# A two-layer image network on one core: next round's rows turned while this round is turned back, and seams of the image convolution moved in wide transfers

## The chip, the cores and the metric

The kernel runs on one core of one Trainium2 chip. It is one launch. The metric is the device time in microseconds of that launch, as the median of several runs; each change is set against the kernel before it, timed on the same chip. Engines: TensorE (PE) multiplies matrices into PSUM, VectorE (DVE), ScalarE (ACT) and GpSimd (POOL) work on tiles, SyncE (SP) issues DMAs. Each engine has one queue of instructions that it takes in order; they wait for each other on semaphores.

## The reference, cut to what matters

The input x is 4 images of 96 channels, 256 x 256, f32. Two layers follow each other; each normalises by groups of channels, computes, and adds its result to its input.

```python
def _L0_conv_ref(x, ...):                     # x here: group-normalised
    dsx = x.reshape(B, C, gh, GS, gw, GS).max(axis=(3, 5))   # 8 x 8 windows, 4096 of them
    ...                                       # each window's three most similar windows, and weights
    xw = ...                                  # windows as (N, 64 positions, C)
    context = jnp.einsum('nk,nkpc->npc', w, xw[sim_index])
    q, k, v = xw @ Wq + bq, context @ Wk + bk, context @ Wv + bv
    lepe = _dwconv3x3(x_img, lepe_w, lepe_b)  # 3 x 3 depthwise, zero-padded inside each 8 x 8 window
    attn = jax.nn.softmax(jnp.einsum('npc,nqc->npq', q, k) * scale, axis=-1)
    out = jnp.einsum('npq,nqc->npc', attn, v) + lepe
    return out @ Wp + bp                      # and back to image layout

def _L1_conv_ref(x, ...):                     # x here: group-normalised
    xz = jnp.einsum('oc,bchw->bohw', in_proj_w, x)
    xc, z = (xz[:, :C], xz[:, C:])
    xc = silu(conv3x3_depthwise(xc) + conv_b) # over the whole 256 x 256 image
    ...                                       # two scans over the 65536 positions, forward and backward
    y = layer_norm(y) * out_norm_w + out_norm_b
    return scale_w * (out_proj_w @ (y * silu(z)))

x = x + _L0_conv_ref(_gn(x), ...)
x = x + _L1_conv_ref(_gn(x), ...)
```

## The kernel before

The stages run one after the other, with a barrier of all engines between them: weights folded (`setup_weights`), statistics and maxima of x (`image_stats`), the similar windows (`top_windows`), the depthwise convolution inside the windows (`window_convs`), attention (`attend`), the input projection (`project_in`), the depthwise convolution over the image (`image_convs`), two scans (`scan_pass`), and normalisation, gate and output (`norm_gate_out`). The change touches `window_convs` and `image_convs`, and moves the loads of six constants.

**`window_convs` (L383 to L552).** The unit of storage is a strip: 8 image rows of one image, 96 channels on 96 partitions x 2048 values (`RT`), 768 KB; it holds 32 windows. There are NT = 128 strips, taken in 16 rounds of Q = 8. A strip of x sits in `l_xr` (8 slots); ScalarE normalises it into `l_xn` (NS = 4 slots, window after window) and stores it to `mid_xg` in HBM, from which a later stage gathers windows. A round has three parts:
- *turned*: TG = 32 units of four TensorE transposes (L527) bring two windows at a time from channels-on-partitions to positions-on-partitions, through `l_pt` in PSUM (2 banks, unit g in bank g % 2); the copy to `l_xt` is VectorE's for even units and ScalarE's for odd ones (L416). A strip (GPR = 4 units) can be turned once ScalarE has normalised it (L452), and ScalarE issues its store (L458) in between, on its own queue.
- *product*: for each of 96 channels one matmul with a 128 x 128 matrix that holds the nine taps for two windows (L539), in 12 groups of 8, through `l_pm`, copied back into `l_xt` by VectorE and ScalarE in turn (L420).
- *turned back*: 32 units of four transposes (L547) into `l_pt`, copied by ScalarE into `l_lc` (L470), projected by one matmul with `wp1` (L512) into `l_pw`, and added by VectorE to the strip of x (L490). GpSimd issues the store of each finished strip to `mid_part` (L501), waits for it and frees the slot; SP, waiting for that, issues the load of the next strip (L431).

The engines' programs are loops over the rounds, so part follows part: the next round's first transpose stands behind this round's last projection in TensorE's queue. `l_pt` serves both transposes.

**`image_convs` (L1175 to L1368).** One channel after another: 256 image rows of 4 images; two loads of 512 KB (L1221) and four stores of 256 KB (L1226) per channel, all issued by SP; TensorE multiplies with banded matrices that cover 64 rows at a time (L1342), so that the rows next to each cut between two such bands (rows 63 and 64, and so on: CUTS = 3 cuts per image) come out wrong. These are the seams: for each group of SEAM = 6 channels (NS = 16 groups) they are computed apart, from 4 rows around each cut (`v_seam_x`, 96 partitions = image, row, channel) by twelve matmuls (L1323) into 48 partitions, then ScalarE (L1367) into `v_seam_u`. Before, GpSimd loads all seam rows at the start: 48 DMAs (L1267), each for one image, one row and one cut, 6 partitions x 16 groups x 256 values; the first seam waits for all of them (L1318). The stores (L1257) are issued by SP after all channels: 24 DMAs of the same form.

## Time and profile before

| | us |
|---|---|
| median of 3 runs (lowest, highest) | 10671.41 (10638.6, 10678.61) |
| the profiled execution: time, span | 10668.65, 10666.9 |
| TensorE busy, of the span | 9018.5 (85%) |
| VectorE busy | 6713.5 (63%) |
| ScalarE busy | 5960.9 (56%) |
| GpSimd busy | 3294.2 (31%) |
| window convolution: first load issued, next stage's first | 785.6, 2553.4 |
| image convolution: first load issued, next stage's first | 6050.9, 6855.4 |

How to read it: the span is one execution, and the sum of a stage's changes comes off it. Busy shares are averages over stages that are bound by different engines, so the rows below are of single stretches. In them a line Lnn is a line of the kernel before; `out<-in` are tiles by their names; "x8" counts instructions that are merged in one row; a bracket holds the idle time of the engine before a row and what ended it. SPq, ACTq and POOLq rows are the queues' own work, DMA issues among them. PEclk is the granted clock of TensorE as a share of 2.4 GHz. A DMA share is the mean busy share of 16 DMA engines.

### The profile page before, as it was taken

How to read it: one execution, taken by the hardware profiler on the slowest of the kernel's cores; microseconds unless marked ns; L12 is line 12 of the kernel's file. 1: busy time of each engine (PE TensorE's matmuls, PEld its weight loads, DVE VectorE, ACT ScalarE, POOL GpSimd, SP SyncE). 2: the span in 40 equal slices, each digit the busy share in tenths (PEclk: the TensorE clock that was granted, in tenths of full speed). 3: DMA queues.
4: the chain of work that ended last, by engine and by line, in shares of the span. 5: the costliest groups of instructions: out<-in, count | busy, mean ns of one | idle time of the engine just before them, and what ended most of it. 6: DMA issues, size and time to landing. Idle time of an engine off the chain costs nothing. (4 is left out here: it accounts for less than half of the span.)

```text
span 10666.9 us, 141682 instructions
## 1 busy us (share of the span) xinstructions
PE 9018.5 (85%) x45522; PEld 4870.8 (46%) x45522; DVE 6713.5 (63%) x7204; ACT 5960.9 (56%) x7223; POOL 3294.2 (31%) x2004
## 2 busy tenths in 40 slices
PE   0477878885888898888899788699998999899999
PEld 0335656564777777777333233233332333333333
DVE  8993433434666666666433233399998999755555
ACT  7734454543555555555233234488886777555555
POOL 0000000001332333332000100177776777544444
PEclk9987878787989999999999899899999999999999
DMA  9606675756777777877799999655546777799999
GB/s 225 157 12 177 165 188 155 193 153 197 234 249 238 248 247 240 252 237 215 255 334 332 251 288 311 213 177 177 177 166 247 263 262 263 230 292 275 279 276 273
DMA packets 994767, 2432.02 MB, mean 228 GB/s; under 512 B 461181, under 2 KB 660893, under 8 KB 834717
## 3 DMA queue, kind: packets, MB, share of 16 engines
q1 hardware_dynamic: 525734, 1919.47, 58.8%
q0 software_dynamic: 73472, 407.44, 11.8%
q10 hardware_dynamic: 395264, 100.67, 4.5%
q8 instruction: 245, 4.01, 0.2%
q14 instruction: 52, 0.43, 0.0%
HBM read 1518.97 MB, written 908.33 MB: 228 GB/s over the span
## 5 line engine op out<-in xcount | busy, mean ns | idle before, releaser
L1618 POOL TENSOR_TENSOR s_db<-s_dl,s_ui 128x1024 f32<-128x1024 f32 x384 | 910.0, 2370 | 827.0 <-DVE s_dl L1656 827.0
L1612 POOL TENSOR_TENSOR s_acc<-s_yt,s_acc 128x1024 f32<-128x1024 f32 x384 | 909.0, 2367 | 501.3 <-DVE s_yt L1651 256.7
L1645 DVE TENSOR_TENSOR_SCAN s_hs<-s_da,s_hs,s_p_b 128x1024 f32<-128x1024 f32 x384 | 900.7, 2346 | 40.2 <-ACT s_da L1561 0.5
L1826 POOL TENSOR_TENSOR o_gt<-o_tn,o_zi 96x1024 f32<-96x1024 f32 x256 | 602.9, 2355 | 840.7 <-DVE o_tn L1809 840.7
L1506 PE MATMUL s_p_c<-s_xd,s_pick 128*128 128x512 f32 x1536 | 753.2, 613 | 16.2
L1506 PE MATMUL s_p_d<-s_xd,s_wdt 128*128 128x512 f32 x1536 | 736.5, 602 | 7.5 <-DVE s_dl L1656 5.8
L795 PE MATMUL d_p_o<-d_at,d_vt 128*96 128x128 f32 x4096 | 575.3, 301 | 192.2 <-DVE d_pr L955 178.6
L1156 DVE TENSOR_SCALAR p_xo<-p_px,p_bcur 96x1024 f32<-96x1024 f32 x256 | 327.6, 1280 | 580.4 <-PE p_pz L1126 545.2
L1807 DVE TENSOR_TENSOR o_tn<-o_p_y,o_rs 96x1024 f32<-96x1024 f32 x256 | 312.4, 1220 | 583.5 <-ACT o_rs L1783 583.5
L1342 PE MATMUL v_pc<-v_xi,v_band 64*64 64x512 f32 x4608 | 520.7, 601 | 169.3 <-issue 113.4
L795 PEld LDWEIGHTS d_p_o<-d_at,d_vt 128*96 128x96 f32 x4096 | 533.0, 184 | 220.9 <-issue 200.7
L1171 ACT ACTIVATE p_zo<-p_pz,p_bcur 96x1024 f32<-96x1024 f32 x256 | 283.4, 1110 | 626.2 <-DMA mid_zs<-p_zo 416.9
L927 DVE SCALAR_TENSOR_TENSOR d_mix<-d_near,nbr_w,d_mix 128x1536 f32<-128x1536 f32 x256 | 489.8, 1913 | 226.5 <-DMA d_near<-mid_xg,d_idx 187.0
L527 PE MATMUL l_pt<-w_ident,l_xn 96*128 96x96 f32 x2048 | 385.0, 364 | 291.8 <-ACT l_xt L416 237.4
L761 PEld LDWEIGHTS d_p_v<-w_wvp,d_cx 96*128 96x128 f32 x4096 | 540.1, 199 | 176.9 <-issue 137.2
L501 POOL DMA_DIRECT2D mid_part<-l_xr x128 | 65.1, 508 | 1726.1 <-DVE l_xr L490 1573.3
L1016 POOL TENSOR_TENSOR d_ex<-d_ex,d_rs 128x512 f32<-128x512 f32 x256 | 288.5, 1127 | 994.3 <-DVE d_rs L968 992.7
L761 PE MATMUL d_p_v<-w_wvp,d_cx 96*128 96x96 f32 x4096 | 563.6, 282 | 29.3 <-ACT d_vt L877 29.3
L490 DVE TENSOR_TENSOR l_xr<-l_pw,l_xr 96x512 f32<-96x512 f32 x512 | 351.5, 687 | 364.2 <-PE l_pw L512 364.2
L741 PE MATMUL d_p_t<-d_xw,d_gcur 96*97 96x512 f32 x1024 | 522.6, 635 | 57.5 <-issue 53.6
L872 ACT ACTIVATE d_tq<-d_p_t,d_gbcur 97x1024 f32<-97x1024 f32 x256 | 285.3, 1114 | 483.6 <-PE d_p_t L741 481.2
L990 POOL DMA_INDIRECT d_near<-mid_xg,d_idx x384 | 473.7, 1233 | 264.8 <-POOL d_idx L978 99.1
(182 smaller groups left out, 19671.3 us busy)
## 6 DMA issues: line engine op xcount, KB each, us to landing
s_ui<-mid_u SPq DMA_DIRECT2D x384, 512.0 KB, 4.4
a_x<-in_x SPq DMA_DIRECT2D x128, 768.0 KB, 9.6
l_xr<-in_x SPq DMA_DIRECT2D x128, 768.0 KB, 7.5
mid_xg<-l_xn ACTq DMA_DIRECT2D x128, 768.0 KB, 7.2
mid_part<-l_xr POOLq DMA_DIRECT2D x128, 768.0 KB, 6.9
d_pr<-mid_part SPq DMA_DIRECT2D x128, 768.0 KB, 5.4
d_xw<-in_x SPq DMA_DIRECT2D x128, 768.0 KB, 5.6
mid_x<-d_pr SPq DMA_DIRECT2D x128, 768.0 KB, 4.6
```

The source lines that it names most:

```text
L527: mm = nc.tensor.transpose(pt[g % 2][:, i * C:(i + 1) * C], xn[:, g // GPR % NS, 2 * pair:2 * pair + 2, :].rearrange("c n s -> c (n s)"), ...
L741: mm = nc.tensor.matmul(p_t[:, h * 512:(h + 1) * 512], gcur[:, (side + k // BODY) % 2, :], row[:, lo:lo + 8], start=True, stop=True)
L761: mm = nc.tensor.matmul(p_v[:, j * C:(j + 1) * C], windows(k, lo, lo + 2, side)[0:C].rearrange("c n s -> c (n s)"), w["wvp"][:], start=Tru ...
L795: mm = nc.tensor.matmul(p_o[:, 2 * j:2 * j + 2, :, :].rearrange("c n r k -> c (n r k)"), vt[:, k % 2, j, :], at[:, k % 2, 2 * j:2 * j + 2, ...
L927: nc.vector.scalar_tensor_tensor(quarter(h), near_in[:, piece(h, j), :], nbr_w[:, t, j:j + 1], quarter(h), ALU.mult, ALU.add).then_inc(sum ...
L990: pool.indirect_dma_start(near_in[:, piece(h, j), :], None, near[:], bass.IndirectOffsetOnAxis(idx[:, h % 2, j:j + 1], 0)).then_inc(got[pi ...
L1342: mm = nc.tensor.matmul(pc[j % 2 * GROUPS + 2 * t + r][64 * h:64 * h + 64], band[lines, j % 2, dx, :], xi[lines, j % SLOTS, t, 2 * h:2 * h ...
L1506: mm = nc.tensor.matmul(to[:, h * MM:(h + 1) * MM], lhs[rows, h, :], xd[rows, s % 2, :], start=True, stop=True)
L1612: nc.gpsimd.tensor_tensor(to, yt[:, g, :], to, ALU.add).then_inc(added, 1)
L1618: nc.gpsimd.tensor_tensor(db[:, m, :], dl[:, m, :], ui[:, ss, gg, :], ALU.mult).then_inc(gained, 1)
L1645: nc.vector.tensor_tensor_scan(hs[:, m % 4, r], da[:, m % 2, r], p_b[:, r], hs[:, (m + 1) % 4, last:last + 1], ALU.mult, ALU.add).then_inc ...
L1826: nc.gpsimd.tensor_tensor(gt[:, kk % 4, :], tn[:, kk % 2, :], zi[:, slot(kk), half(kk)], ALU.mult).then_inc(gated, 1)
```

## The change

- `window_convs`: the loops over rounds are written out. After the product of round j, one loop of TG + LAG = 46 steps turns unit p back (p < 32), projects unit p - 2, and turns unit p - 14 of round j + 1. The forward transposes go through `l_pm` (four banks, `turn_bank`) instead of `l_pt`. Their copies are VectorE's, but for odd units of round 0 and of the last 14 units of a round, which are ScalarE's.
- x has 10 slots instead of 8, and its loads are issued by ScalarE, behind a wait for the slot's store, at the steps in `LOAD_AT`; the next round's strips are normalised at the steps in `NORM_AT`. `l_xn` has 3 slots instead of 4; their stores to `mid_xg` are issued by SP. GpSimd issues the stores to `mid_part` without waiting for each. The scale and bias are read from `gscale` and `gbias` directly.
- `image_convs`: seam rows are loaded per group of channels, 3 DMAs of 96 partitions (channel, image, row) x 256 values, two groups ahead; the seams of a group are stored when they are done, 6 DMAs of 24 partitions, behind a wait for that group's own stores. GpSimd issues both. The seam constants are laid out to match.
- `centre`, `mean`, `wo`, `onwb`, `scale` are loaded in the last stage and `inw` in the projection stage, instead of at the start.

```diff
-    seams = np.stack([np.kron(np.eye(B), np.kron(np.eye(4, k=1 - dy)[:, 1:3], np.eye(SEAM))) for dy in range(3)],
-                     axis=1).astype(np.float32)
+    seams = np.stack([np.einsum("ij,kl,rs->ikrslj", np.eye(SEAM), np.eye(B), np.eye(4, k=1 - dy)[:, 1:3]
+                                ).reshape(SEAM * B * 4, 2 * B * SEAM) for dy in range(3)], axis=1).astype(np.float32)
...
     Q = 8
-    M = GH // Q
-    NS = 4
+    ROUNDS = NT // Q
+    NX_SLOTS = 10
+    NS = 3
     TG = Q * PAIRS // 4
     GPR = TG // Q
     MG = C // 8
+    BEHIND = 2
+    LAG = 14
+    NORM_AT = {2: 0, 6: 1, 18: 2, 22: 3, 26: 4, 30: 5, 34: 6, 39: 7}
+    LOAD_AT = {GPR * q + 11: q for q in range(Q)}
...
+        def on_act(j, g):
+
+            return g % 2 == 1 and (j == 0 or g >= TG - LAG)
...
+        def turn_bank(g):
+
+            first = 4 * (g // 2 % 2)
+            return pm[g % 2][:, first:first + 3, :].rearrange("p c n -> p (c n)")
...
+                for t in range(NT):
+                    sp.wait_ge(xn_ready, t + 1)
+                    sp.dma_start(xg[:, t, :, :], xn[:, t % NS, :, :]).then_inc(xg_out[t % NS], 16)
+                for s in range(NS):
+                    sp.wait_ge(xg_out[s], (NT - s + NS - 1) // NS * 16)
             @block.scalar
+                def load(t):
+                    slot = t % NX_SLOTS
+                    if t >= NX_SLOTS:
+                        act.wait_ge(part_out[slot], t // NX_SLOTS * 16)
+                    nc.scalar.dma_start(xr[:, slot, :], x[:, t // GH, t % GH, :]).then_inc(x_in[slot], 16)
+
+                def normalise(t):
+                    b = t // GH
+                    act.wait_ge(x_in[t % NX_SLOTS], t // NX_SLOTS * 16 + 16)
+
+                    wait(act, xg_out[t % NS], t // NS * 16)
+                    wait(act, turned, (t - NS + 1) * GPR)
+                    nc.scalar.activation(
+                        xn[:, t % NS, :, :].rearrange("c n (r k) -> c n r k", r=GS),
+                        xr[:, t % NX_SLOTS, :].rearrange("c (r n k) -> c n r k", r=GS, k=GS), ACT.Identity,
+                        scale=gscale[:, b:b + 1], bias=gbias[:, b:b + 1]).then_inc(xn_ready, 1)
+
+                def turn_copy(j, g):
+                    if on_act(j, g):
+                        act.wait_ge(turned, j * TG + (g + 1))
+                        turn_out(nc.scalar.copy, g).then_inc(turned_act, 1)
+
+                def back_copy(j, g):
+                    act.wait_ge(back, j * TG + (g + 1))
+                    wait(act, projected, j * TG + (g - 1))
+                    nc.scalar.copy(lc[0:C, g % 2, :], pt[g % 2][0:C, :]).then_inc(back_out, 1)
+
+                for t in range(NX_SLOTS):
+                    load(t)
+                for q in range(Q + 1):
+                    if q < Q:
+                        normalise(q)
+                    if q:
+                        for g in range((q - 1) * GPR, q * GPR):
+                            turn_copy(0, g)
+                act.wait_ge(ones, 1)
+                for j in range(ROUNDS):
+                    more = j < ROUNDS - 1
+                    for g in range(1, MG, 2):
+                        act.wait_ge(conved, j * MG + (g + 1))
+                        conv_out(nc.scalar.copy, g).then_inc(conved_act, 1)
+                    for p in range(TG + LAG):
+                        if p < TG:
+                            back_copy(j, p)
+                        if p in LOAD_AT and j * Q + LOAD_AT[p] + NX_SLOTS < NT:
+                            load(j * Q + LOAD_AT[p] + NX_SLOTS)
+                        if more and p in NORM_AT:
+                            normalise((j + 1) * Q + NORM_AT[p])
+                        if more and p >= LAG:
+                            turn_copy(j + 1, p - LAG)
 
...
+                def add(j, g):
+                    slot, s = (j * Q + g // GPR) % NX_SLOTS, g % GPR
+                    dve.wait_ge(projected, j * TG + (g + 1))
+                    res = xr[:, slot, :].rearrange("c (r n k) -> c n r k", r=GS, k=GS)[:, s * 8:(s + 1) * 8]
+                    nc.vector.tensor_tensor(res, pw[g % 2][:], res, ALU.add).then_inc(added, 1)
+
+                for g in range(TG):
+                    turn_copy(0, g)
+                for j in range(ROUNDS):
                     for g in range(0, MG, 2):
                         dve.wait_ge(conved, j * MG + (g + 1))
                         conv_out(nc.vector.tensor_copy, g).then_inc(conved_dve, 1)
-                    for g in range(TG):
-                        q, s = g // GPR, g % GPR
-                        dve.wait_ge(projected, j * TG + (g + 1))
-                        res = xr[:, q, :].rearrange("c (r n k) -> c n r k", r=GS, k=GS)[:, s * 8:(s + 1) * 8]
-                        nc.vector.tensor_tensor(res, pw[g % 2][:], res, ALU.add).then_inc(added, 1)
+                    for p in range(TG + LAG):
+                        if BEHIND <= p < TG + BEHIND:
+                            add(j, p - BEHIND)
+                        if j < ROUNDS - 1 and p >= LAG:
+                            turn_copy(j + 1, p - LAG)
             @block.gpsimd
+                    pool.wait_ge(added, (t + 1) * GPR)
+                    pool.dma_start(part[:, t, :], xr[:, t % NX_SLOTS, :]).then_inc(part_out[t % NX_SLOTS], 16)
...
             @block.tensor
+                def turn(j, g):
+
+                    n = j * TG + g
+                    if g >= 4:
+                        pe.wait_ge(turned_act if on_act(j, g - 4) else turned_dve,
+                                   copied_by_act(n - 3) if on_act(j, g - 4) else copied_by_dve(n - 3))
+                    if g % GPR == 0:
+                        pe.wait_ge(xn_ready, j * Q + (g // GPR + 1))
+                    for i in range(4):
+                        pair = (g % GPR) * 4 + i
+                        mm = nc.tensor.transpose(
+                            turn_bank(g)[:, i * C:(i + 1) * C],
+                            xn[:, (j * Q + g // GPR) % NS, 2 * pair:2 * pair + 2, :].rearrange("c n s -> c (n s)"),
+                            w["ident"][0:C, 0:C])
...
+                    for p in range(TG + LAG):
+                        if p < TG:
+                            turn_back(j, p)
+                        if BEHIND <= p < TG + BEHIND:
+                            project(j, p - BEHIND)
+                        if j < ROUNDS - 1 and p >= LAG:
+                            turn(j + 1, p - LAG)
...
-                for b in range(B):
-                    for r in range(4):
-                        for cut in range(CUTS):
-                            first = (b * 4 + r) * SEAM
-                            pool.dma_start(seam_x[first:first + SEAM, :, cut, 1:W + 1],
-                                           by_group(xc)[:, :, b, 62 + 64 * cut + r, :]).then_inc(seam_in, 16)
+                def load(g):
+                    for cut in range(CUTS):
+                        first = 62 + 64 * cut
+                        pool.dma_start(seam_x[:, g, cut, 1:W + 1],
+                                       xc[g * SEAM:(g + 1) * SEAM, :, first:first + 4, :]).then_inc(seam_in[g % 2], 16)
+
+                load(0)
+                load(1)
+                for g in range(NS):
+
+                    pool.wait_ge(seam_acted, len(CUT_PARTS) * (g + 1))
+                    if g + 2 < NS:
+                        load(g + 2)
+                    for s in range(SLOTS):
+                        pool.wait_ge(u_out[s], (2 * g + 3) * (16 * B))
+                    for cut in range(CUTS):
+                        for r in range(2):
+                            pool.dma_start(u[g * SEAM:(g + 1) * SEAM, :, 63 + 64 * cut + r, :].rearrange(
+                                               "c b w -> b c w"),
+                                           seam_u[r * B * SEAM:(r + 1) * B * SEAM, g, cut, :]).then_inc(seam_out, 16)
+                pool.wait_ge(seam_out, 16 * 2 * CUTS * NS)
...
-                    if i == 0:
-                        pe.wait_ge(seam_in, 16 * 4 * CUTS * B)
+                    pe.wait_ge(seam_in[i % 2], 16 * CUTS * (i // 2 + 1))
```

## Rows read from the trace of the kernel before

**Rows 1.** Stretches of one round: us; busy PE, PEld, DVE, ACT, POOL; PEclk, DMA share, GB/s

```profile
1668.40:1710.00 41.60, 25.58 (x130) 19.40 (x128) 14.63 (x18) 28.08 (x24) 0.51 (x1) 0.53 0.99 231
1710.00:1735.40 25.40, 24.17 (x193) 24.02 (x193) 7.35 (x6) 6.07 (x6) 0.00 (x0) 0.90 0.01 3
1735.40:1777.00 41.60, 41.37 (x191) 24.50 (x192) 20.73 (x31) 18.95 (x33) 3.55 (x7) 1.00 0.68 219
```

**Rows 2.** Instructions by line, window convolution: ns min/median/max, first and last start us

```profile
L527 PE MATMUL l_pt<-w_ident,l_xn x2048: 245/367/424, 793.7 to 2466.8; 96*128 96x96 f32 x187
L539 PE MATMUL l_pm<-l_xt,wconv x3072: 274/275/578, 841.7 to 2492.0; 128*128 128x128 f32 x192
L490 DVE TENSOR_TENSOR l_xr<-l_pw,l_xr x512: 686/687/690, 868.5 to 2535.8; 96x512 f32<-96x512 f32 x171
L416 DVE COPY l_xt<-l_pt x256: 828/844/869, 794.7 to 2466.1; 128x384 f32<-128x384 f32 x128
L452 ACT ACTIVATE l_xn<-l_xr,l_coef x128: 2074/2076/2096, 791.6 to 2459.8; 96x2048 f32<-96x2048 f32 x128
L470 ACT COPY l_lc<-l_pt x512: 582/582/584, 866.7 to 2534.0; 96x512 f32<-96x512 f32 x171
```

**Rows 3.** ScalarE in order of time, one turn part: start us, us

```profile
1674.45 6.05 ACTq L458 DMA_DIRECT2D mid_xg<-l_xn  x1
...
1680.60 0.83 ACT L416 COPY l_xt<-l_pt 128x384 f32<-128x384 f32 x1 [3.72 <-issue]
```

**Rows 4.** TensorE in order of time, turn part and part back

```profile
1700.00 1.54 PE L527 MATMUL l_pt<-w_ident,l_xn 96*128 96x96 f32 x8 [1.02 <-ACT l_xt L416]
...
1738.10 1.02 PE L512 MATMUL l_pw<-l_lc,w_wp 97*96 97x512 f32 x2
1739.40 1.02 PE L512 MATMUL l_pw<-l_lc,w_wp 97*96 97x512 f32 x2
```

**Rows 5.** DMA by queue over the window convolution; its issues; landing of normalised rows

```profile
q10 hardware_dynamic: 395264, 100.67, 27.5%
q1 hardware_dynamic: 14336, 100.67, 18.4%
...
mid_part<-l_xr POOLq DMA_DIRECT2D x128, 768.0 KB, 6.9
DMA to landing us min/median/max: 5.4/7.2/19.9
```

**Rows 6.** DMA by queue in one turn part: packets, MB, share

```profile
q10 hardware_dynamic: 24403, 6.22, 70.8%
q1 hardware_dynamic: 336, 2.36, 18.2%
```

**Rows 7.** Image convolution, steady stretch: engines, then DMA packets of it

```profile
6186.00:6791.00 605.00, 538.80 (x4504) 209.40 (x4500) 210.65 (x1025) 245.23 (x390) 0.00 (x0) 1.00 1.01 312
DMA packets 191219, 187.63 MB, mean 313 GB/s; under 512 B 8579, under 2 KB 191180, under 8 KB 191180
```

**Rows 8.** Image convolution, first 140 us: DMA, then order of time

```profile
DMA packets 16831, 17.59 MB, mean 126 GB/s; under 512 B 3450, under 2 KB 15544, under 8 KB 16824
q0 software_dynamic: 3840, 4.75, 47.8%
...
6063.90 0.15 DVE L1291 COPY v_cbc<-v_cb 128x1 f32 x1 [12.64 <-DMA v_seam_cb<-in_seam_cb]
6085.59 8.12 PE L1342 MATMUL v_pc<-v_xi,v_band 64*64 64x512 f32 x48 [44.26 <-DMA v_xi<-mid_xc]
```

**Rows 9.** Image convolution's end: seam matmuls, order of time, one stretch

```profile
L1323 PE MATMUL v_pc<-v_seam_x,v_seam_band x192: 377/485/631, 6186.0 to 6795.0; 96*48 96x512 f32 x96, 96*48 96x256 f32 x96
6800.29 48.55 SPq L1257 DMA_DIRECT2D mid_u<-v_seam_u  x24
6855.40 0.38 SPq L1458 DMA_DIRECT2D s_wx<-in_scan_x  x1
6800.00:6847.00 47.00, 0.00 (x0) 0.00 (x0) 0.00 (x0) 0.00 (x0) 0.00 (x0) 0.50 0.30 44
```

More of the change, by code:

```diff
@@ L492, in _ @@
             @block.gpsimd
             def _(pool):
[L494 to L504 removed]
+                for t in range(NT):
+                    pool.wait_ge(added, (t + 1) * GPR)
+                    pool.dma_start(part[:, t, :], xr[:, t % NX_SLOTS, :]).then_inc(part_out[t % NX_SLOTS], 16)
@@ L506, in _ @@
+                for s in range(NX_SLOTS):
+                    pool.wait_ge(part_out[s], (NT - s + NX_SLOTS - 1) // NX_SLOTS * 16)
             @block.tensor
             def _(pe):
+                def turn(j, g):
[11 more added lines that the diff above has]
+                            w["ident"][0:C, 0:C])
+                    mm.then_inc(turned, 1)
@@ L508, in project, with turn_back @@
+                def turn_back(j, g):
+                    wait(pe, back_out, j * TG + (g - 1))
+                    for i in range(4):
+                        mm = nc.tensor.transpose(pt[g % 2][0:C, i * 128:(i + 1) * 128], xt[:, g, :, i], w["ident"][:])
+                    mm.then_inc(back, 1)
                 def project(j, g):
-                    pe.wait_ge(back_out, j * TG + (g + 3))
-                    pe.wait_ge(added, j * TG + (g + 1))
+                    pe.wait_ge(back_out, j * TG + (g + 1))
+                    wait(pe, added, j * TG + (g - 1))
@@ L1751, in step @@
                         pe.wait_ge(normed, m + 3)
-                        product(p_y[kk % 2], w["centre"][:], yi[:, slot(kk), half(kk)], centred)
+                        product(p_y[kk % 2], centre[:], yi[:, slot(kk), half(kk)], centred)
                     if live(-1):
@@ L1757, in step @@
                         pe.wait_ge(finished, m)
[L1758 removed]
+                        product(p_o, wo[:], gt[:, (k - 1) % 4, :], projected)
                     if live(2):
```

178 lines of the change are left out of this document (53 added, 125 removed).

## The prediction, made before the changed kernel ran

> **What bounds the kernel now.** The page's table of engines names no single bound (TensorE busy 85%, VectorE 63%, ScalarE 56%), so I read by stage, with stretches first, then the order of time inside one stretch, then DMA. The change touches two stages in earnest: the window convolution (from 785.6 us, its first load, to about 2543 us) and the image convolution (from 6050.9 to 6855.4 us).
>
> The window convolution runs 16 rounds, one after the other, in three parts that don't overlap [rows 1]: rows turned (41.6 us), the nine-tap product (25.4 us), turned back and projected (41.6 us), together 108.6. Its first product matmul starts at 841.7 and its last forward turn at 2466.8 [rows 2]; with 2 us for the last copy, (2468.8 - 841.7)/15 = 108.5 us a round. In the turn part TensorE has a granted clock of 0.53, is idle for 16 us, and the DMA engines are at 0.99; in the product they are at 0.01; in the part back TensorE is busy 41.4 of 41.6 us at clock 1.00 and DMA stands at 0.68 [rows 1]. So the turn part is paced by ScalarE, which has one normalisation (2.08 us) and two of the four copies (0.84 each) per row strip, and by DMA at its start: ScalarE's own store of normalised rows holds its queue 6.05 us, and a copy behind it comes 3.72 us late [rows 2, 3]. The part back is bound by TensorE at 1.30 us a step (32 steps), from one pair of projection matmuls to the next [rows 4].
>
> The image convolution is DMA-bound for most of its time: 1.01 share, 312 GB/s, over 605 us [rows 7]. At its two ends DMA does far less: in the first 140 us it is as busy and moves 126 GB/s [rows 8]; and after the last unit SP issues 24 seam stores in 48.55 us, during which all compute is idle and DMA moves 44 GB/s [rows 9].
>
> **The window convolution, term by term.** The new loop has, per round, the product (25.4 us, left as it is) and then 46 steps (TG + LAG): turned back in steps 0 to 31, projected two steps later, next round's turn from step 14 to 45.
> - Steps 0 to 13 hold what a step holds today: 14 x 1.30 = 18.2 us.
> - Steps 14 to 31 add one unit of four forward transposes. Eight of them take 1.54 us at clock 0.50, of which the last is 0.367 [rows 2, 4]: (1.54 - 0.367)/7 = 0.17 us each at half clock. This part of the round is to run at the clock of the part back, 1.00, thus 0.085 each, 0.34 a unit. Ends for a unit: 0.34 and, if the clock fell, 0.67. I take 0.34, for a TensorE with this load was granted 1.00 throughout. 18 x (1.30 + 0.34) = 29.5 us.
> - Do the others keep up in these 18 steps? VectorE: one addition 0.687 and one copy 0.844 = 1.53 us against 1.64 [rows 2]: just. If its two waits per step cost it 0.2 us, it binds and a round costs 2 us more. ScalarE: back copy 0.582 each step, and per four steps one normalisation 2.08 and one x issue, 0.38 as SP's takes for a load [rows 2, 9]: 1.20 us average, but in lumps. `l_lc` has two slots and the projection now runs two steps behind, so a back copy of step p waits for the projection issued in the same step (1.3 us after its start) and ends at 1.9; behind a normalisation the copy of p + 1 ends at 1.9 + 2.08 + 0.58 = 4.6, with an x issue 5.0. TensorE's transposes of p + 3 want it at 3 x 1.3 = 3.9 in the early steps (late by 0.7, twice) and at 3 x 1.64 = 4.9 in the middle (late by 0.1 to 0.2, four to six times): 2.5 us a round.
> - Steps 32 to 45 are 12 steps of turning alone after two more projections. ScalarE has 7 copies x 0.84, two normalisations 4.15, two x issues 0.76 = 10.8 us; VectorE 7 x 0.844 + 2 x 0.687 = 7.3; TensorE 14 x 0.34 = 4.8, so ScalarE sets it, about 11.5 us with its waits. TensorE's idleness here lets its clock fall, and the product then starts at half clock as it does now (0.90 over the whole of it [rows 1]); its 25.4 us already hold that.
>
> Without DMA a round is 25.4 + 18.2 + 29.5 + 2.5 + 11.5 = 87.1 us.
>
> **What is late next: DMA.** The whole stage moves three streams of 100.67 MB: normalised rows out in 256-byte pieces 27.5% of the 16 engines, x in 18.4%, sums out as much as x, in pieces of the same size [rows 5]. Of 1758 us and 128 strips that is 3.78, 2.53 and 2.53 us per strip, 8.84 together, 70.7 us a round. In the steady steps a strip comes each 4 x 1.64 = 6.6 us, so the engines fall behind by 2.2 us per strip. Which stream then waits shows in the present turn part: the packets of the 256-byte stream take 70.8% for 24403 packets and those of x 18.2% for 336 [rows 6], 19.5 ns against 364 ns each, so where streams alternate by packet the 256-byte stream gets little; its landing spreads from 5.4 to 19.9 us [rows 5]. With three slots, the normalisation of strip q waits for the store of strip q - 3. Counting from the start of the loop: the first store of a round goes out at step 2 (4.7 us); strip 7 is to be normalised at step 39, nominally at 57 us (50.2 for 32 steps, then 5.4 of ScalarE's work before it and its waits). By then there must be done 8 sum stores (20.2), 7.5 x loads (19.0) and the stores of strips 0 to 4 (18.9): 58 us of DMA work from 4.7, thus 63 us. The stall is 63 - 57 = 6 us, in front of ScalarE's instructions: behind that wait stand its copies of the last units, and the product for them. What is left (three stores, 11.3 us, and the last load) drains under the 25.4 us of the product, where DMA is idle today.
>
> The x loads themselves are issued by ScalarE behind a wait for the slot's sum store: that store goes out in step 4q + 5 and is wanted in step 4q + 11, 6 x 1.3 to 1.64 = 7.8 to 9.8 us later, against a median landing of 6.9 [rows 5]. Small stalls there fall in the same 6 us, since both are the same DMA work. Ends of this term: 0 (the buffers absorb all) and 14 (no DMA at all is hidden in the product: 4.7 + 70.7 + 25.4 = 100.8 us). I take 6: a round is 93 us.
>
> Sum: 15 rounds have a next round to turn: 15 x (108.5 - 93) = 233 us. Round 0's turn part stands alone as before (56 us from the first load): ten loads instead of eight ahead of it add 5 us of DMA, the freed ScalarE queue gives back about as much (its holds, up to some 6 us each [rows 3], no longer stand ahead of copies); taken as 0. The last round has no turning, as now. SP's queue has nothing but the stores left, so a hold there keeps nobody waiting but the next store. The stage's loops are written out now, some 16 times the code for TensorE; the image convolution's TensorE code is written out as well, and TensorE is busy 539 of 605 us there at clock 1.00 [rows 7], so I cost that at 0.
>
> **The image convolution.** Seam loads: 48 of 96 KB that write six partitions each, 279 ns a packet (47.8% of 140 us x 16 engines over 3840 packets), and all DMA together moves 126 GB/s [rows 8]; in the steady stretch a packet takes 600 us x 16/191219 = 50 ns [rows 7]. After the change each load writes 96 partitions and only six stand at the start. The stage then begins with constants and first strips (about 4.8 MB): constants are seen at 6063.9 [rows 8], so the first channel at about 6066 instead of 6085.6, and there is no slow stretch behind it. From 6186.0 the 15 further groups of six channels take (6795.0 - 3.6 for its twelve matmuls - 6186.0)/15 = 40.4 us each [rows 9]; 7.1 MB of seam rows inside 201.3 MB of image add 3.5%: 41.8 us. Last seam at 6066 + 16 x 41.8 = 6735 instead of 6791.3: 56 us. The tail: 6795 to 6855.4 = 60 us now [rows 9]; after, the last channel's stores land (5 us until the first seam store stands today, 3 more allowed), six stores are issued (0.4 each) and land (2 us, the pace of today's: 48.55/24), and the stage ends (6.6 us, as from 6848.8 to 6855.4 today): 19 to 20 us, a gain of 40. Together 96 us.
>
> The six-partition stores show a DMA share of 0.30 [rows 9], near 6 of 16 engines. The Trainium skill (DMA: Bandwidth & Descriptors, Why a DMA increments its semaphore by 16 and not by 1) says that a DMA uses the largest number of engines up to 16 that divides the slowest dimension of both sides; this case's trace agrees. By that rule the new loads, 96 partitions from six channels, still use six engines and the new stores four, so width brings no more engines; the next rival prices it if the packets stay as slow.
>
> **Small edits.** Six constants are loaded less at the start, five more at the head of the last stage and one in the projection stage: SP issues as many (0.38 us each [rows 9]), each time ahead of the stage's first work, so the net is 0.
>
> Sum: 233 + 96 = 329 us. The profiled execution took 10668.65 (span 10666.9 and 1.75 around it), 2.8 below the median: 10671.4 - 329 = **10342 us**.
>
> **Rivals.**
> - *DMA does not bind* (the ten slots and the idle product absorb it). For: the 70.7 us fit in 87.1. Against: 8.84 per 6.6 us in the middle. 15 x (108.5 - 87.1) + 96 = 417: 10254 us.
> - *DMA binds fully*, the product stays uncovered. For: three slots only. 15 x (108.5 - 100.8) + 96 = 212: 10459 us. Against: the last three stores need nobody.
> - *Seam packets stay at 279 ns*: 6912 packets x 279 ns/16 = 121 us of all engines in a DMA-bound stage instead of 22: the 96 us become about 0. 10438 us. Against: the slowness shows where six partitions are written or read.
> - *Slower than before*: ScalarE's wait for the slot's sum store. Six steps must last at least one landing L, from step 5 to step 39: a round is 25.4 + 6.5 + 34 L/6 + 5 = 36.9 + 5.67 L. At the 6.9 us of today it is slack; with L = 15 for every strip (of the 256-byte stream the longest is 19.9 [rows 5]) a round is 122, 15 x 13.5 - 96 = +107: 10778 us. It decides from L = 13.8. Against: the loads and sum stores have the large packets and get their turn first.
>
> **How the numbers follow.** Forecast 0.55; DMA not binding 0.18; binding fully 0.14; seam packets slow 0.09; slower 0.04. The likeliest case by itself: 10290 to 10400 (a stall of 3 to 9 us, the image convolution 80 to 105). The range: 10200 to 10460. Below 0.5%, about 53 us, a change can't be told from none here: faster 0.95, same 0.02, slower 0.03.
>
> **What would show it.** The product's starts 91 to 95 us apart; its granted clock low for 4 us; ScalarE's largest wait in the window convolution on DMA of the normalised rows or of x in the last third of a round, and DMA above 0.8 over the stage; forward transposes at half their present spacing. In the image convolution: 312 GB/s from the first channel, groups of about 42 us, and under 25 us from the last seam to the scan's first load. A round above 100 us, or VectorE never idle in the middle steps, would make the step on DMA wrong.

## The result, and the profile after

The kernel after takes 10280.8 us (median of 4 runs, 10265.2 to 10304.0), the kernel before, run beside it, 10666.1 (10638.6 to 10678.6). The ratio is 0.9644, with an interval of 0.9614 to 0.9674: faster, by 385 us of the medians, against a forecast of 329 (10342 us, range 10200 to 10460). The profiled execution of after is the slowest of its four: 10304.0 us (span 10302.2), thus 364.7 us below before's span. By stage, from the first load of each to the first of the next:

| stage | before | after | difference | predicted |
|---|---|---|---|---|
| up to the window convolution's first load | 785.6 | 775.8 | -9.8 | 0 |
| window convolution | 1767.8 | 1521.1 | -246.7 | -233 |
| attention and projection | 3497.5 | 3504.5 | +7.0 | 0 |
| image convolution | 804.5 | 685.4 | -119.1 | -96 |
| the rest | 3811.5 | 3815.4 | +3.9 | 0 |

The three stages that the change hardly touches add up to +1.1 us. They moved by up to 10 us each, and so they do without an edit: in the last experiment below, the same code reaches the window convolution's first load at 784.6 us instead of 775.8. A difference of that size is not read as an effect here. The same holds inside a stage: the image convolution of after, unchanged in five of the kernels below and taken over whole in a sixth, lasts between 673.8 and 687.7 us there.

**The window convolution.** The product's matmuls run from 831.4 to 2235.6 us (last line below). One product lasts 24.3 us from its first matmul's start to its last's, so a round takes (1404.2 - 24.3)/15 = 92.0 us. The forecast was 93, before had 108.5.

Stretches of one round of the kernel after (columns as in [rows 1]), then the product by its line:

```profile
831.00:2212.00 1381.00, 1206.44 (x7683) 909.05 (x7684) 726.16 (x945) 677.61 (x796) 61.06 (x120) 0.91 0.72 204
1688.00:1707.00 19.00, 17.58 (x83) 10.10 (x82) 8.24 (x12) 11.62 (x16) 1.02 (x2) 1.00 0.69 178
1707.00:1737.00 30.00, 29.97 (x183) 19.45 (x181) 26.18 (x37) 18.01 (x22) 2.53 (x5) 1.00 1.03 301
1737.00:1755.00 18.00, 8.39 (x54) 6.73 (x54) 6.64 (x9) 9.41 (x9) 0.51 (x1) 0.66 1.03 299
1755.00:1780.00 25.00, 23.92 (x192) 23.75 (x192) 7.35 (x6) 5.96 (x7) 0.00 (x0) 0.90 0.20 46
...
L585 PE MATMUL l_pm<-l_xt,wconv x3072: 274/275/553, 831.4 to 2235.6; 128*128 128x128 f32 x192
```

In [rows 1] there was one stretch with DMA full and TensorE half idle, and one with TensorE full and DMA at 0.68. Now TensorE is busy throughout the steps that do both (third row: 29.97 of 30 us at clock 1.00, where the DMA engines are full as well), and its idleness has shrunk to the tail, steps 32 to 45 (fourth row: 8.39 of 18 us busy at clock 0.66, DMA full there too). The product still begins below full clock (0.90 over the whole of it, as before).

TensorE in order of time, the same round:

```profile
1661.72 24.53 PE L585 MATMUL l_pm<-l_xt,wconv 128*128 128x128 f32 x192 [1.01 <-ACT l_xt L438]
1687.40 1.09 PE L563 MATMUL l_pt<-w_ident,l_xt 128*96 128x128 f32 x8 [1.15 <-issue]
...
1693.47 0.69 PE L563 MATMUL l_pt<-w_ident,l_xt 128*96 128x128 f32 x4 [0.59 <-ACT l_lc L481]
...
1706.08 0.60 PE L563 MATMUL l_pt<-w_ident,l_xt 128*96 128x128 f32 x4
1706.52 1.02 PE L570 MATMUL l_pw<-l_lc,w_wp 97*96 97x512 f32 x2
1707.38 0.49 PE L554 MATMUL l_pm<-w_ident,l_xn 96*128 96x96 f32 x4
1707.71 0.61 PE L563 MATMUL l_pt<-w_ident,l_xt 128*96 128x128 f32 x4
...
1735.53 1.02 PE L570 MATMUL l_pw<-l_lc,w_wp 97*96 97x512 f32 x2
...
1751.35 2.83 PE L554 MATMUL l_pm<-w_ident,l_xn 96*128 96x96 f32 x16 [5.80 <-ACT l_xn L468]
1755.19 5.04 PE L585 MATMUL l_pm<-l_xt,wconv 128*128 128x128 f32 x23 [1.01 <-ACT l_xt L438]
```

This round lasts 93.5 us from product to product. Its terms: product 25.7 (predicted 25.4); steps 0 to 13, from 1687.40 to 1706.08, 18.7 (18.2 + the lumps); steps 14 to 31 up to 1735.53, 29.45 (29.5); tail 19.7 (11.5 + 6). A forward unit costs 0.33 us, from 1707.38 to 1707.71 (0.34 predicted). The lumps (copies held up behind a normalisation), 2.5 us in the forecast, are two stalls of 0.59 us in the early steps and none in the middle.

**Where the stall of the tail is.** ScalarE and the queues of the same tail in order of time:

```profile
1729.88 25.61 SPq L450 DMA_DIRECT2D mid_xg<-l_xn  x4
1733.11 0.51 POOL L538 DMA_DIRECT2D mid_part<-l_xr  x1 [6.04 <-DVE l_xr L520]
...
1739.04 0.51 POOL L538 DMA_DIRECT2D mid_part<-l_xr  x1 [5.42 <-DVE l_xr L520]
1739.04 2.08 ACT L468 ACTIVATE l_xn<-l_xr,gbias,gscale 96x2048 f32<-96x2048 f32 x1
1742.12 0.32 ACTq L460 DMA_DIRECT2D l_xr<-in_x  x1
1742.48 1.52 ACT L438 COPY l_xt<-l_pm 128x384 f32<-128x384 f32 x2 [1.36 <-DMA mid_part<-l_xr]
1748.67 0.32 ACTq L460 DMA_DIRECT2D l_xr<-in_x  x1
1749.11 2.09 ACT L468 ACTIVATE l_xn<-l_xr,gbias,gscale 96x2048 f32<-96x2048 f32 x1 [5.11 <-DMA mid_part<-l_xr]
```

Waits of the window convolution on a DMA or on the normalisation (engine, line, what ended it: us in total, times, longest; a single one of 0.9 us is left out):

```profile
PE l_pm L554 <- ACT l_xn L468: 93.5, 30, 7.1
ACT l_xn L468 <- DMA mid_part<-l_xr: 59.4, 14, 6.4
ACT l_xt L438 <- DMA mid_part<-l_xr: 24.0, 14, 2.5
ACT l_xn L468 <- DMA l_xr<-in_x: 1.9, 1, 1.9
```

59.4 + 24.0 us over 15 rounds is 5.6 us a round: the predicted 6. But what is waited for is `mid_part<-l_xr`, the store of the sums. The normalisation at 1749.11 is not what waits: ahead of it on ScalarE stands the x load of step 39, issued at 1748.67, and that one waits for its slot's last sum store, issued at 1739.04. The load of step 35 waits likewise for the one of 1733.11. SP's row shows its four stores of normalised rows issued back to back over 25.61 us; no engine waits for them in this tail. The forecast had put the stall at the wait of strip 7's normalisation for the store of normalised rows three strips back, and no such wait is among these rows.

**The image convolution.** Its end in order of time, then two stretches, its steady part and its end:

```profile
6473.26 0.47 ACT L1417 ACTIVATE v_seam_u<-v_pc,v_seam_cb 48x256 f32<-48x256 f32 x1 [0.61 <-PE v_pc L1373]
6478.77 3.44 POOL L1316 DMA_DIRECT2D mid_u<-v_seam_u  x6 [28.66 <-DMA mid_u<-v_uo]
6486.79 0.37 SPq L1508 DMA_DIRECT2D s_wx<-in_scan_x  x1
...
5850.00:6470.00 620.00, 542.31 (x4497) 210.96 (x4496) 208.47 (x1021) 244.73 (x390) 76.85 (x132) 0.99 1.01 315
6472.00:6500.00 28.00, 3.66 (x12) 1.32 (x12) 0.34 (x3) 2.60 (x4) 3.44 (x6) 0.59 0.62 207
```

The seam matmuls run from 5847.5 to 6472.8, their last twelve from 6469.15: 15 groups of 41.4 us (predicted 41.8, before 40.4). From the last seam's activation to the scan's first load it is 13 us. The DMA engines are at 1.01 with 315 GB/s throughout, as in [rows 7]; what [rows 8] and [rows 9] show at the two ends is gone. (The second stretch reaches 13 us into the scans, whose loads are in its 207 GB/s.)

### The profile page after: what moved, and what is told of

Its sections match the earlier page's. It is cut to its first block and busy times, and to the rows that moved or that the text cites. A ratio compares the mean times of both kernels' runs of the same rounds, so it can differ in the third digit from the quotient of the medians.

```text
span 10302.2 us, 138474 instructions
## 1 busy us (share of the span) xinstructions
PE 8883.8 (86%) x45522; PEld 4783.3 (46%) x45522; DVE 6794.7 (66%) x7339; ACT 5846.7 (57%) x7080; POOL 3357.9 (33%) x2100
## 3 DMA queue, kind: packets, MB, share of 16 engines
q0 software_dynamic: 76544, 409.81, 11.5%
## 5 line engine op out<-in xcount | busy, mean ns | idle before, releaser
L805 PE MATMUL d_p_v<-w_wvp,d_cx 96*128 96x96 f32 x4096 | 561.6, 282 | 18.5 <-ACT d_vt L921 18.4
L1797 PE MATMUL o_p_o<-o_gt,o_wo 96*96 96x512 f32 x1024 | 503.7, 615 | 41.7 <-DVE o_xi L1856 41.3
```

What stands on the lines that cost most here:

```text
L805: mm = nc.tensor.matmul(p_v[:, j * C:(j + 1) * C], windows(k, lo, lo + 2, side)[0:C].rearrange("c n s -> c (n s)"), w["wvp"][:], start=Tru ...
L1797: mm = nc.tensor.matmul(p[:, q * 512:(q + 1) * 512], lhs, rhs[:, q * 512:(q + 1) * 512], start=True, stop=True)
```

## The experiments

Two theories stood after the result. **Bandwidth**: the short tail of a round asks for more DMA work than fits, whichever wait shows it. **Order**: ScalarE meets a wait for a landing ahead of work that is due, and another order removes it. The letters A and B in the texts put on record before each run change places from one to the next; they are translated where they matter. For the image convolution: **W**, the width of the seam transfers, against **T**, their time.

**The seam part alone.** The kernel before with the new `image_convs` and its constants:

```diff
-                            pool.dma_start(seam_x[first:first + SEAM, :, cut, 1:W + 1],
-                                           by_group(xc)[:, :, b, 62 + 64 * cut + r, :]).then_inc(seam_in, 16)
...
+                        pool.dma_start(seam_x[:, g, cut, 1:W + 1],
+                                       xc[g * SEAM:(g + 1) * SEAM, :, first:first + 4, :]).then_inc(seam_in[g % 2], 16)
```

> Only the image convolution's seam transfers are as after the change (their constants laid out to match); the window convolution and the places of the constants are as before. Theory (the two parts add up): the stages' bounds give 1767.8 - 1521.1 = 246.7 us to the window convolution and 804.5 - 685.4 = 119.1 us to the image convolution, so this kernel takes 10666 - 119 = 10547 us, within 15, and its image convolution 685 us from its first load to the scan's. Rival (part of the 119 us is owed to other things, such as the place of the constants or what the stage before leaves in the queues): the stage takes over 700 us here and the kernel over 10562.

Measured: 10564.6 us, ratio 0.9899 (0.9884 to 0.9914), 108.5 us below before; the stage lasts 680.3 us instead of 804.5, which is 124 less. So the stage's gain is all the seams' own and needs nothing of the rest. The kernel as a whole came 17 us above its expectation, just beyond the 15 allowed and past the rival's mark of 10562, but outside this stage, whose mark (over 700 us) the rival missed. In the profiled executions the excess lies in three stages that were not edited: 6 us ahead of the window convolution, 6 in it, 9 in what follows the image convolution. Kernels with the same code there differ by as much, so no cause is claimed.

**All seam loads at the start, but wide.**

```diff
-                load(0)
-                load(1)
+                for g in range(NS):
+                    load(g)
```

The first seam also waits for all 48 loads, as in the kernel before.

> After the change, but all 48 wide seam loads are issued at the start of the image convolution, and the first seam waits for all. Theory W (the old loads were slow because each wrote six partitions): with 96 partitions each the 4.7 MB pass at the pace of the rest, 15 us at 313 GB/s; GpSimd needs 48 x 0.60 = 29 us to issue them, and the first seam stands by 10 us later than after at most, so the stage takes 685 to 695 us. Theory S (what helped is that they are spread over the stage): the first 100 us move under 200 GB/s as before, the first seam is 60 us or more later, and the stage takes over 730 us.

Measured, one run: 10283.7 us; the stage lasts 697.8 us, 3 above the expected range, 12.4 more than after and 107 less than before. The first seam's activation stands 60 us after the stage's start, in after 49; of after and before the first seam matmul stands at 46 and at 135 ([rows 9], 6186.0 - 6050.9). A stretch of this front, the issues, and the loads' queue over the first 60 us (packets, MB, share):

```profile
5780.00:5830.00 50.00, 41.01 (x304) 15.28 (x308) 14.71 (x72) 16.36 (x26) 16.06 (x28) 0.85 1.06 297
5768.34 27.72 POOL L1302 DMA_DIRECT2D v_seam_x<-mid_xc  x48 [954.32 <-POOLq L85]
...
q0 software_dynamic: 2304, 4.73, 31.7%
```

DMA moves 297 GB/s where [rows 8] shows 126, and the 4.7 MB of seam rows take 0.317 x 60 x 16 = 304 us of engine time instead of 0.478 x 140 x 16 = 1071. W holds at the front: of the 89 us by which the first seam comes earlier (135 - 46), spreading the loads is worth 11 (60 - 49) and the width the other 78. Width and size come together here: the old packets carry 1.24 KB on average (4.75 MB in 3840), the new ones 2.05 (4.73 MB in 2304), and no run changes one alone.

**All seam stores at the end.** The loop of the stores is split off and follows all channels:

```diff
-                    for s in range(SLOTS):
-                        pool.wait_ge(u_out[s], (2 * g + 3) * (16 * B))
+                for s in range(SLOTS):
+                    pool.wait_ge(u_out[s], (2 * NS + 1) * (16 * B))
+                for g in range(NS):
```

> After the change, but GpSimd stores all 96 seam blocks only when all channels are done. Theory T (the tail got short because the stores went under the channels): 90 more issues of 0.58 us = 52 us come back at the end, the stage takes 737 us instead of 685, as long a tail as before the change. Rival W (the tail got short because the stores are wide, 24 partitions instead of six): under 25 us come back.

Measured, one run: 10330.8 us; the stage lasts 732.4, 47 more than after. GpSimd's issues, then a stretch inside them:

```profile
6450.35 54.74 POOL L1317 DMA_DIRECT2D mid_u<-v_seam_u  x96 [83.79 <-DMA mid_u<-v_uo]
...
6470.00:6510.00 40.00, 0.00 (x0) 0.00 (x0) 0.00 (x0) 0.00 (x0) 35.09 (x62) 0.50 0.16 39
```

The new stores with nothing beside them move 39 GB/s, no better than those of before with 44 [rows 9]. T holds at the back: the tail got short because the stores lie under the channels. The 39 GB/s are not the price of the transfers but of their issues: 54.74/96 = 0.57 us each for 24 KB. To the DMA engines the wide stores are cheaper, a share of 0.16 at 39 GB/s against 0.30 at 44, about 60% of the time per byte.

**The last two loads of x issued behind the tail's copies.** Against the bandwidth theory, which the text below calls B; its A is the order theory:

```diff
-    LOAD_AT = {GPR * q + 11: q for q in range(Q)}
+    LOAD_AT = {GPR * q + 11: q for q in range(Q - 2)}
...
+                    for q in range(Q - 2, Q):
+                        if j * Q + q + NX_SLOTS < NT:
+                            load(j * Q + q + NX_SLOTS)
```

> After the change, but ScalarE issues the round's last two x loads (slots of strips 6 and 7) behind its last copy of turned rows instead of in steps 35 and 39. The round of after is 92.0 us, and ScalarE waits there 1.7 and 4.2 us for a sum store to land. Theory A (only their place in ScalarE's queue costs: nothing else in the tail is short of DMA): both waits go and nothing replaces them; a round becomes 92.0 - 5.9 = 86.1, the kernel is 15 x 5.9 = 88 us faster than after, about 10190. Theory B (the round's DMA work is the bound, as the prediction had it: the store of normalised rows three strips back is waited for instead): the wait turns up at the last normalisation, the round stays within 2 us of 92, the kernel within 30 us of after, above 10250.

Measured: 10235.5 us, ratio 0.9592 (0.9576 to 0.9607); products from 827.2 to 2178.9, so a round takes 88.5 us. Its waits of ScalarE on DMA:

```profile
ACT l_xn L468 <- DMA l_xr<-in_x: 23.3, 12, 2.4
ACT l_xn L468 <- issue: 12.0, 3, 4.2
```

The wait for the sums is gone from the tail and 3.5 us a round with it, less than the 5.9 that the order theory had promised (86.1 us a round) and more than the 2 that the bandwidth theory allowed. The other 2.4 came back as (23.3 + 12.0)/15, mostly a normalisation that waits for its x. That x is the load of step 31, for the slot that strip 5 of the round has just left: in one round it is issued at 1610.25, and strip 7 is normalised when it has landed, at 1619.11, 8.9 us later. (The row that ends in "issue" names no releaser.) Order holds for most of the stall; the rest is once more a landing too close to its use.

**The normalised rows stored in pieces of 8 KB.** The same 768 KB per strip, laid out in HBM so that each partition writes one piece; the attention behind it gathers other data.

```diff
-    xg = d["xg"].rearrange("(t n) (c s) -> c t n s", n=GW, c=C)
+    xg = d["xg"].rearrange("(t n) f -> t (n f)", n=GW).rearrange("t (c n s) -> c t n s", c=C, n=GW)
```

> After the change, but the normalised rows are stored in pieces of 8 KB, one per partition, instead of 256 bytes (the layout in HBM is another, so what attention gathers and the output are not the reference's; bytes, places in the queues and waits are the same). Theory A (the wait at steps 35 and 39 is for DMA work: 3.78 us of engines per strip for the small pieces, and landings of 9 to 10 us): a strip costs 2.5 us like the others, the sum stores land in 5 to 6 us, and ScalarE's waits for them fall from 5.9 us a round to under 2: a round of about 87 to 88 us. Rival B (the distance is too short by itself: the last strip's store goes out at step 34 and the six steps behind it last 5 us whatever DMA does): the waits stay above 4 us.

Measured, one run: 10296.2 us, and a round takes 93.7 us (products from 828.4 to 2258.8), 1.7 more than in after. The bandwidth theory (A in the text above) falls in the form in which it was put: the DMA work went down and the stall went up. The rival's mark, waits above 4 us, came out: the last store and its load lie too close together. DMA by queue over the window convolution (packets, MB, share of 16 engines), first of after, then of this kernel with its waits of ScalarE; q1 carries the normalised rows, q10 x:

```profile
q1 hardware_dynamic: 368304, 93.80, 30.2%
q10 hardware_dynamic: 13216, 92.81, 22.5%
```

```profile
q1 hardware_dynamic: 13430, 94.35, 18.4%
...
ACT l_xn L468 <- DMA mid_part<-l_xr: 99.9, 14, 9.6
ACT l_xt L438 <- DMA mid_part<-l_xr: 8.6, 6, 2.7
```

(99.9 + 8.6)/15 = 7.2 us a round, against 5.6. Over all sum stores the median landing is 5.7 us against 5.8 in after, but the longest 13.4 against 10.8. A likely reason is to be read in the ten microseconds in which the last sum store of a round is under way, first after (1739 to 1749), then this kernel (1659 to 1669), by queue again:

```profile
q10 hardware_dynamic: 193, 1.39, 39.9%
q1 hardware_dynamic: 2814, 0.72, 31.9%
q0 software_dynamic: 159, 1.08, 27.0%
```

```profile
q1 hardware_dynamic: 221, 1.56, 42.0%
q10 hardware_dynamic: 164, 1.10, 28.3%
q0 software_dynamic: 114, 0.79, 19.4%
```

q0 carries the sums. In small pieces the normalised rows get 0.72 MB through and the sums 1.08; in large ones 1.56 and 0.79. In after, the stream that nobody waits for moves less than the one on which ScalarE waits; in large pieces it moves the most of the three. That this is the whole cause of the 1.7 us is inferred from these shares in one round of each kernel. The Trainium skill (DMA: Bandwidth & Descriptors, Queues, rings and completion order) says that each DMA engine takes in turn the queues for which it has work and drains a whole packet of one before it goes to the next. The counts here agree in part: with large pieces in all three queues they are within a factor of two of each other (221, 164, 114) but not equal, so turn-taking alone does not give the shares; the pieces of 256 bytes do not alternate one for one with the large ones (2814 to 193 and 159), and a packet in the page's sense can hold several of them.

**No overlap.** `LAG` 34 turns the next round only when the turning back is over; banks, slots, and queues stay those of after. By the rule in `on_act` ScalarE now copies every odd unit of turned rows. The loads of x stay at their steps, the two of the tail too.

```diff
-    LAG = 14
-    NORM_AT = {2: 0, 6: 1, 18: 2, 22: 3, 26: 4, 30: 5, 34: 6, 39: 7}
+    LAG = 34
+    NORM_AT = {2: 0, 6: 1, 18: 2, 38: 3, 42: 4, 46: 5, 50: 6, 54: 7}
```

> After the change, but next round's rows are turned only behind the last projection (LAG 34 instead of 14, with normalisations moved along), with the copies halved between VectorE and ScalarE there. Theory (the gain of the window convolution is the overlap): the 14 + 18 steps of 1.30 us come back as 41.6 us and the 32 units follow by themselves at the copies' and normalisations' pace, some 32 to 36 us (four PSUM banks now, and two strips are normalised ahead): a round of 25.4 + 43 + 34 = 102 us, the kernel 15 x 10 = 150 us slower than after, about 10430. Rival (the gain is in the PSUM banks, the slots and the queues, and the overlap is worth little): under 96 us a round, under 10340.

Measured: 10403.5 us, ratio 0.9752 (0.9737 to 0.9767); products from 824.6 to 2350.7, a round takes 100.1 us. So of the 16.5 us a round that after gains, 8.1 go with the overlap and 8.4 stay without it. This is not a clean price, for the kernel has stalls of its own. Its waits of ScalarE on the sum stores, then one round of TensorE:

```profile
ACT l_xt L438 <- DMA mid_part<-l_xr: 76.5, 18, 6.6
ACT l_lc L481 <- DMA mid_part<-l_xr: 40.3, 13, 4.3
...
1652.97 1.09 PE L563 MATMUL l_pt<-w_ident,l_xt 128*96 128x128 f32 x8 [1.15 <-issue]
...
1701.53 1.49 PE L554 MATMUL l_pm<-w_ident,l_xn 96*128 96x96 f32 x16
...
1731.00 4.26 PE L585 MATMUL l_pm<-l_xt,wconv 128*128 128x128 f32 x23 [1.01 <-ACT l_xt L438]
```

The waits are (76.5 + 40.3)/15 = 7.8 us a round, against 5.6 in after, and no kernel has both the late loads and no overlap. In this round the part turned back takes 48.6 us from its first transpose to the first of the turn part, and the turn part 29.5 to the product; between the same marks before has 43.3 and 40.1 (1735.39, 1778.65 and 1818.71). So the turn part alone is some 10 us shorter, and the part back gives about 5 of them away. Three things can have shortened the turn part, and no run parts them: ScalarE is no longer held by the store of normalised rows [rows 3], the first two strips are normalised ahead, and the turned rows go through four PSUM banks instead of two. The forecast had counted all in one sum with the overlap.

**Strips 0 and 1 normalised under the product.** On top of the late loads; ScalarE has time between its copies of the product:

```diff
-    NORM_AT = {2: 0, 6: 1, 18: 2, 22: 3, 26: 4, 30: 5, 34: 6, 39: 7}
+    NORM_AT = {18: 2, 22: 3, 26: 4, 30: 5, 34: 6, 42: 7}
...
+                        if more and g in (5, 9):
+                            normalise((j + 1) * Q + (g == 9))
```

> As e2 (late loads), and further the next round's strips 0 and 1 are normalised, and so stored, during the product, where DMA stands still, and strip 7 at step 42 instead of 39, behind two copies. A round of e2 is 88.5 us with 2.4 us of waits for x or the stores in front of strip 7. Theory (DMA work crowds into steps 14 to 45, and 7.6 us of it can move): the two early stalls of 0.6 us go, the wait goes to under 0.5 and the two copies come under it: a round of 84.5 to 85.5 us, the kernel 45 to 60 us faster than e2, about 10180. Rival (ScalarE's 4.2 us in the product delay its copies there, or the wait stays, since x loads and not stores are late): a round above 87 us.

Measured: 10215.4 us, ratio 0.9575 (0.9559 to 0.9591); a round takes 86.3 us (products from 827.8 to 2146.6). That is 1 to 2 us above the expected round and 20 us below the late loads, where 45 to 60 were expected. The intervals of this ratio and of the late loads' overlap, so the gain of the 2.2 us a round rests on the traces: the early stalls of 0.59 us are gone, and of waits on DMA this is all that is left, 0.7 us a round against the 2.4 of the late loads:

```profile
ACT l_xn L468 <- DMA mid_xg<-l_xn: 9.7, 7, 3.0
ACT l_xn L468 <- DMA l_xr<-in_x: 1.0, 2, 0.6
```

**Eight loads instead of ten ahead of round 0**, on top of that; the other two follow its copies:

```diff
-                for t in range(NX_SLOTS):
+                for t in range(Q):
                     load(t)
...
+                for t in range(Q, NX_SLOTS):
+                    load(t)
```

> As e7, and further only eight x loads instead of ten go ahead of the first round's stores. In after ScalarE sits 20.6 us in front of strip 3 of the first round, since the store of strip 0 makes way for ten loads. Theory (the small pieces wait for all the loads ahead of them): two loads less, 5 us less, once: first product at about 51 us after the first load instead of 55.6. Rival: the stall only moves to a later strip, and the first product stays within 1 us of 55.6.

Measured: 10210.9 us, ratio 0.9570 (0.9554 to 0.9586). The first product starts 48.9 us after the first load (54.5 without this edit, 55.6 in after); in the time of the whole it can't be told apart. ScalarE in round 0, after and then this kernel:

```profile
812.10 2.09 ACT L468 ACTIVATE l_xn<-l_xr,gbias,gscale 96x2048 f32<-96x2048 f32 x1 [20.57 <-issue]
```

```profile
814.19 2.09 ACT L468 ACTIVATE l_xn<-l_xr,gbias,gscale 96x2048 f32<-96x2048 f32 x1 [14.39 <-issue]
```

That is strip 3, the first that needs a slot of normalised rows again. The rows name no releaser; that strip 3 waits for the first store in 256-byte pieces, and that this store lands only behind the large loads of x, is inferred from the order of ScalarE's work and from the 6.2 us by which two loads fewer shorten the wait. This last kernel is the fastest: its interval lies below that of after (0.9614 to 0.9674), and the medians differ by 70 us.

## Why the prediction was right, and where a step of it was not

- *The round, 93 us.* Measured 92.0. In the round shown, steps 0 to 31 were forecast at 18.2 + 29.5 + 2.5 = 50.2 and take 48.1: the lumps were sized at 2.5 and come to 0.4 net, since the middle steps have none. The tail without its stall was forecast at 11.5 and takes 19.7 - 6.5 = 13.2. The two misses cancel.
- *The stall, 6 us.* Measured 5.6, but at another wait. The step that failed is "strip 7 waits for the store of strip 4", with "small stalls there fall in the same 6 us" for the loads of x: the small ones are all of it. The sum behind it, 58 us of DMA work in 57 us of time, took every queue's work as one line to be finished in order. The late loads show that 3.5 us of the stall are a matter of the order on ScalarE, and the 8 KB pieces show that less DMA work does not shorten it. That the sum gave the right size is thus partly luck. What the forecast missed in its own terms is the length of "6 x 1.3 to 1.64" in the tail: from the last sum store at 1739.04 ScalarE reaches its load at 1749.11 - 5.11 = 1744.0, after 5 us and not 7.8 to 9.8, while the store takes 9.6.
- *The rival in which ScalarE's load waits for the sum store* had the right wait and the wrong price. It took one long landing for every strip and needed 13.8 us to make the kernel slower; here only the last two stores of a round come late, because the tail's steps are shorter than the 1.64 us of the others and three streams share the DMA engines there. The last sum store is issued at 1739.04 and the load behind it at 1748.67, 9.6 us later.
- *DMA not binding* (10254 us): against it stand the 5.6 us. Close to it come the late loads with 88.5 us a round, where it had 87.1. *Binds fully* (100.8 us a round): excluded by 92.0; the rest drains under the product, with DMA at 0.20 there.
- *DMA above 0.8 over the stage*: missed, 0.72. The mark did not follow from the forecast's own numbers: 70.7 us of DMA work in rounds of 93 is 0.76.
- *The image convolution, 96 us.* Measured 119 in after, 124 with the seams alone; the 5 us between them are within the spread of this stage. Both ends were sized too low. The front was forecast as 16 groups of 41.8 us behind a first channel 15 us after the stage's start, a gain of 56. The last seam comes 667.8 us after the start instead of 740.4, a gain of 73: the first channel starts at 12.3 us (3 earlier), the first group takes 5847.5 - 5813.7 = 34 us (8 less, the term that was missed), and 15 groups are 0.4 us shorter each (5). The tail was forecast as 20 us and takes 13.
- *Seam packets stay slow*: excluded by the wide loads at the start, 304 x 1000/2304 = 132 ns a packet for 279 before, at 2.05 KB each for 1.24. What spoke for it was the count of six engines that the Trainium skill's rule gives for old and new loads alike (DMA: Bandwidth & Descriptors, Why a DMA increments its semaphore by 16 and not by 1). No row here counts the engines of the new loads; the packets' time alone decides against the rival.
- *Round 0 and the small edits, 0*: the first product comes 55.6 us after the first load, 56.1 before. Behind the zero stands a stall of 20.57 us, of which the experiment with eight loads takes 6 off; that the freed queue pays for it was not tested.

What stays open: what the 12.0 us stand for that the late loads' row calls issue; which of three things shortens the turn part without overlap; whether it is the width of the seam loads or the size of their packets; and the 17 us of the seam kernel outside its stage.

## What to carry to other kernels

When a stage is filled until its DMA engines are full, ask for each wait by its queue: which engine stands at it, what lies behind it on that engine, and which transfer it is, for the total of DMA work gave the size of the stall here, partly by luck, and neither its place nor its cure. A load that only prepares the round after next belongs behind the copies that are due now. And before a transfer is made more efficient, look at who shares the engines with it: here the cheaper stream came with a slower store for the one engine that waited.

## What the runs showed of the hardware that was not expected

- Cutting the DMA engines' share of a stream from 30.2% to 18.4%, by pieces of 8 KB instead of 256 bytes, went with a round 1.7 us longer; in ten microseconds of a round's tail the sums moved 0.79 MB instead of 1.08. That the second is the cause of the first is inferred.
- With ten loads of x queued ahead ScalarE stands 20.57 us before the first strip that needs a used slot of normalised rows, with eight 14.39. The rows name no releaser; the store in 256-byte pieces is the likely one.
- With loads of 96 partitions in place of six DMA moves 297 GB/s beside the images instead of 126. Stores of 24 partitions and 24 KB with nothing beside them move 39 GB/s, set by an issue of 0.57 us each, at a DMA share of 0.16; stores of six partitions and 96 KB moved 44 at 0.30.
